# Expert weights loaded once per expert into a ring, and found by a register, in a two-layer transformer kernel

## The chip, the cores and the metric

The kernel is one program on one core of a Trainium2 chip, with one launch. Its metric is device time in microseconds (us): 1152.88 in the median of three runs, 1151.72 to 1153.59.

## The reference

The reference runs six sublayers over x, 16 sequences of 64 tokens with 256 features: cross-attention, self-attention, a dense set of experts, cross-attention, a linear recurrence, and a last block of causal attention and a mixture of experts. Only the last part, the mixture, is touched by the change:

```python
logits = x @ router_w + router_b
topv, topi = jax.lax.top_k(logits, TOP_K)                  # 2 of 8 experts for each token
topw = jax.nn.softmax(topv, axis=-1)
h1 = jnp.einsum('bsd,edf->ebsf', x, W1) + b1[:, None, None, :]   # 256 -> 1024
h2 = jnp.einsum('bsd,edf->ebsf', x, W2) + b2[:, None, None, :]
h = h2 * jax.nn.silu(h1)
eo = jnp.einsum('ebsf,efd->ebsd', h, W3) + b3[:, None, None, :]  # 1024 -> 256
return jnp.einsum('bse,ebsd->bsd', comb, eo)
```

The 1024 tokens make 2048 choices. The reference's own inputs send 294, 110, 257, 457, 201, 310, 210 and 209 of them to experts 0 to 7.

## The kernel before

The five engines run programs of their own and meet at semaphores. The stages stand in the order of the sublayers; a stage is a loop over eight tiles of 128 tokens or over 16 sequences. The last stages are called `ssm` (the recurrence), `rope`, `la` (the causal attention) and the mixture.

**Splitting the weights.** Matmuls of the mixture are in fp16, with each operand split into a high and a low part: `split_product` (lines 486 to 491) makes three matmuls of one product, high by high, high by low, low by high. The weights of an expert are 12 pieces of 128 by 512. Through the stages `sa`, `ffn`, `xa1` and `la`, GpSimd splits the 96 pieces of all experts (`split_piece`, lines 1238 to 1250). SyncE loads the pieces and stores the halves to HBM, as `w_parts` (lines 397 to 427).

**Routing.** After `la`, VectorE finds each token's two experts and counts them. The tokens of an expert are put into blocks of 128 rows: an expert's blocks lie one behind another, in the order of the experts, and their count is the expert's tokens over 128, rounded up. There are always 23 blocks (`BLOCKS`); the inputs above fill 3, 1, 3, 4, 2, 3, 2 and 2, which is 20, and the three left are empty and count as the last expert's. `owner` (line 1839) holds each block's expert and is told of by the semaphore `routed` at 2; `slots` (line 1849) holds each choice's row, at 3. GpSimd then scatters the rows into `x_rows` with 16 indirect DMAs (lines 1398 to 1404).

**The block loop.** For each block SyncE reads the expert's number from `owner` into a register and loads that expert's 12 split pieces, 3 MB, into one of three places of `arena`, and the biases beside them (`load_weights`, lines 433 to 438). The place is `b % 3`, so the same weights are loaded again for each block of an expert. The load for block b+3 goes out when block b has been summed (lines 451 to 454). TensorE (lines 933 to 981) takes for each block, in this order: the transposes of the next block's rows (`turn_block`, 4 matmuls), the two projections up (`hidden`, 32 products, 96 matmuls with 128 columns), and the projection down of the block before (`down`, 8 products, 24 matmuls with 256 columns). In `hidden` the weights are the stationary operand, in `down` the moving one. All addresses in this loop are constants, since the place of the weights follows from b. ScalarE applies silu (line 1197) and copies the sums out (line 1186), VectorE multiplies and splits (lines 1880 to 1889), and SyncE stores the block's rows. At the end GpSimd gathers each token's two rows (line 1409) and VectorE adds them.

`arena` also holds the weights of the earlier stages: the first place of the ring lies under those of `xa0` and `sa`, the second under `sa`, `ffn` and `xa1`, the third under `xa1`, `ssm`, `four` and `la`.

Some earlier loops of TensorE are loops on the chip (`skewed`, lines 93 to 102), and matmuls in them have addresses that depend on the loop's counter: in `ffn` (line 820) the moving operand, the same two addresses in all 32 matmuls of a tile, and in the cross-attentions (line 548) two addresses in four matmuls.

## Time and profile before

| | |
|---|---|
| median of three runs | 1152.88 us (1151.72 to 1153.59) |
| the profiled execution's own time | 1152.05 us |
| its span | 1150.2 us |
| PE (TensorE matmuls) busy | 842.4 us, 73% |
| PEld (TensorE weight loads) busy | 692.3 us, 60% |
| DVE (VectorE) busy | 613.4 us, 53% |
| ACT (ScalarE) busy | 477.1 us, 41% |
| POOL (GpSimd) busy | 394.1 us, 34% |
| HBM read, written | 126.12 MB, 34.34 MB |

The profile is one execution. Its span runs from the first instruction to the last. Matmuls overlap, so a matmul's duration is longer than the distance from its start to the next one's. An engine's name with a q (PEldq, SPq) is its sequencer: register operations, semaphore waits, branches and the issue of DMAs, which do not count as busy. FUSED_REGOPS and ALU_OP are register arithmetic, TENSOR_LOAD reads a number from SBUF into a register. Times are counted from the span's start. The block loop takes from 856.7 to about 1122.6 us.

### The profile page before, as it was taken

Reading aid. Unit: us, or ns where it says so; the run is one execution under the profiler, and the core shown is the slowest. Engines: PE = TensorE matmul, PEld = TensorE weight load, DVE = VectorE, ACT = ScalarE, POOL = GpSimd, SP = SyncE. Lnnn points to the kernel's source line nnn. Section 1 sums busy time; section 2 is a strip of 40 time slices with the busy share of each in tenths; the row PEclk is TensorE's granted clock in tenths of the full one; section 3 lists DMA queues with packets and bytes.
Section 4 is the critical chain, followed back from the end, with each engine's and each line's share of the span. In section 5 each row is a group of like instructions: output and inputs, shape, how many; then the busy total and the mean of one; then the engine's idle time right before and its main releaser. Section 6 shows DMA issues by size and latency. Waiting matters only on the chain.

```text
span 1150.2 us, 25357 instructions
## 1 busy us (share of the span) xinstructions
PE 842.4 (73%) x8692; PEld 692.3 (60%) x8692; DVE 613.4 (53%) x1647; ACT 477.1 (41%) x1715; POOL 394.1 (34%) x577
## 2 busy tenths in 40 slices
PE   2898898699578878988875635775548887688880
PEld 1666665588448766666654514563438877677870
DVE  2477777578546745565563765764314434334342
ACT  1565665356427645565651013664003222222220
POOL 3355655534457453344336323223340000000005
PEclk9999999889789989999995657876558888888885
DMA  7111114523323344334324002111287778887754
GB/s 304 47 47 55 46 46 152 188 76 112 111 73 129 103 135 138 101 102 146 117 74 146 0 0 93 38 38 53 66 326 283 264 264 304 301 303 257 261 208 114
DMA packets 90183, 161.63 MB, mean 141 GB/s; under 512 B 9841, under 2 KB 23921, under 8 KB 89329
## 3 DMA queue, kind: packets, MB, share of 16 engines
q1 hardware_dynamic: 88560, 156.30, 39.5%
q0 software_dynamic: 1536, 4.20, 1.2%
q8 instruction: 53, 0.87, 0.3%
q14 instruction: 34, 0.27, 0.1%
HBM read 126.12 MB, written 34.34 MB: 140 GB/s over the span
## 4 chain that ended last, share of the span: by engine, by line
PE 38%; DVE 14%; ACT 14%; DMA 14%; issue 9%; POOL 8%; SPq 1%; DVEq 1%; POOLq 0%; ACTq 0%; another core or an unknown queue 0%
DMA kbuf<-in_b 11%; ACT probs L1088 5%; PE ps L489 4%; PE ps L490 4%; PE ps L491 4%; PE ps L820 4%; PE ps L526 3%; ACT probs L1047 3%; PE ps L569 3%; PE ps L585 2%; DVE stat L1426 2%; DMA ctx_t<-in_ctx 2%; ACT probs L1038 2%; PE ps L538 2%; PE ps L618 1%
## 5 line engine op out<-in xcount | busy, mean ns | idle before, releaser
L489 PE MATMUL ps<-qbuf,arena 128*128 128x128 f16 x736 | 148.3, 240 | 50.7 <-DMA kbuf<-in_b 50.1
L490 PE MATMUL ps<-qbuf,arena 128*128 128x128 f16 x736 | 148.1, 240 | 0.0
L491 PE MATMUL ps<-qbuf,arena 128*128 128x128 f16 x736 | 147.5, 240 | 0.0
L1880 DVE SCALAR_TENSOR_TENSOR probs<-ps,kbuf,ctx_t 128x128 f32<-128x128 f32 x184 | 51.8, 345 | 172.9 <-ACT ctx_t L1197 172.9
L1218 POOL TENSOR_TENSOR var<-mv,half 128x1 f32<-128x1 f32 x64 | 12.6, 196 | 312.2 <-DVE mv L1427 226.0
L1197 ACT ACTIVATE ctx_t<-ps,kbuf 128x128 f32<-128x128 f32 x184 | 52.6, 368 | 153.6 <-PE ps L491 153.6
L1250 POOL TENSOR_TENSOR piece_out<-piece_in,piece_out 128x512 f16<-128x512 f32 x96 | 113.2, 1179 | 7.7
L489 PEld LDWEIGHTS ps<-qbuf,arena 128*128 128x128 f16 x736 | 80.7, 110 | 52.8 <-DMA kbuf<-in_b 51.9
L1409 POOL DMA_INDIRECT pt<-y_rows,neg x16 | 15.3, 959 | 280.0 <-DMA y_rows<-vbuf 275.4
L1275 POOL TENSOR_TENSOR probs<-probs,gp 128x512 f32<-128x512 f32 x64 | 81.4, 1304 | 52.3 <-ACT probs L1038 52.3
L569 PE MATMUL ps<-pack_const,probs 128*128 128x128 f32 x512 | 77.4, 288 | 28.8 <-DVE vbuf L1468 11.3
L569 PEld LDWEIGHTS ps<-pack_const,probs 128*128 128x128 f32 x512 | 57.7, 145 | 52.9 <-DVE vbuf L1468 13.1
L491 PEld LDWEIGHTS ps<-qbuf,arena 128*128 128x128 f16 x736 | 80.8, 110 | 0.0
L490 PEld LDWEIGHTS ps<-qbuf,arena 128*128 128x128 f16 x736 | 80.6, 110 | 0.0
L526 PE MATMUL ps<-ctx_t,arena 128*128 128x256 f32 x256 | 66.3, 404 | 7.7 <-DMA ctx_t<-in_ctx 5.5
L1249 POOL CAST piece_out<-piece_in 128x512 f16<-128x512 f32 x96 | 60.0, 625 | 34.1 <-DMA piece_in<-in_w 32.8
L1475 DVE COPY pt<-ps 128x512 f32<-128x512 f32 x64 | 44.3, 692 | 47.6 <-PE ps L569 47.5
L1038 ACT ACTIVATE probs<-probs,mx 128x256 f32<-128x256 f32 x128 | 63.2, 496 | 12.6 <-DVE mx L1500 12.6
L538 PE MATMUL ps<-arena,ctx_t 128*128 128x256 f32 x256 | 63.5, 390 | 0.0
L1047 ACT ACTIVATE probs<-ps,mx 128x256 f32<-128x256 f32 x128 | 58.7, 492 | 8.7 <-DVE mx L1511 8.7
L820 PE MATMUL ps<-xt_all,arena 128*128 (+1 forms) x512 | 61.2, 282 | 0.0
L526 PEld LDWEIGHTS ps<-ctx_t,arena 128*128 128x128 f32 x256 | 48.3, 199 | 20.8 <-issue 13.0
(229 smaller groups left out, 2085.2 us busy)
## 6 DMA issues: line engine op xcount, KB each, us to landing
arena<-w_parts SPq DMA_DIRECT2D x23, 3072.0 KB, 10.7
piece_in<-in_w SPq DMA_DIRECT2D x96, 256.0 KB, 2.8
w_parts<-piece_out SPq DMA_DIRECT2D x96, 256.0 KB, 2.1
ctx_t<-in_ctx SPq DMA_DIRECT2D x32, 256.0 KB, 2.7
x_rows<-piece_out SPq DMA_DIRECT2D x1, 2944.0 KB, 16.7
qbuf<-x_rows SPq DMA_DIRECT2D x23, 128.0 KB, 9.4
y_rows<-vbuf SPq DMA_DIRECT2D x23, 128.0 KB, 9.7
arena<-in_xa SPq DMA_DIRECT2D x2, 1282.0 KB, 7.2
```

Of the source, the lines that this page charges most:

```text
L489: pe.matmul(dst, a[0], b[0], start=first, stop=False)
L490: pe.matmul(dst, a[0], b[1], start=False, stop=False)
L491: return pe.matmul(dst, a[1], b[0], start=False, stop=final)
L526: last = pe.matmul(AB[:, hf * KEYS:(hf + 1) * KEYS], wk[:, k, hf * P:(hf + 1) * P], c[:, k, :], start=k == 0, stop=k == DC - 1)
L538: last = pe.matmul(AB[:, 512 + kt * D:512 + (kt + 1) * D], c[:, k, kt * P:(kt + 1) * P], wv[:, k, :], start=k == 0, stop=k == DC - 1)
L569: last = pe.transpose(AB[:, o:o + P], pr[:, 2 * c + n, kt * P:(kt + 1) * P], ident)
L820: last = pe.matmul(S[:, o:o + P], we[:, k, e, hh * P:(hh + 1) * P], XT[:, k, bass.ts(i, P)], start=k == 0, stop=k == DC - 1)
L1038: act.activation(p, p, ACT.Exp, bias=mx[:, s * HEADS + n:s * HEADS + n + 1], scale=-1.0, accum_out=ssum[:, s * HEADS + n:s * HEADS + n + 1])\
L1047: last = act.activation(probs[:, s * 2048 + n * KEYS:s * 2048 + (n + 1) * KEYS], S[:, o:o + KEYS], ACT.Exp, bias=mx[:, s * HEADS + n:s * H ...
L1249: chain.link(pool.tensor_copy(both[:, 0:PIECE], src))
L1250: pool.tensor_tensor(both[:, PIECE:], src, both[:, 0:PIECE], ALU.subtract).then_inc(piece_split, 1)
L1275: pool.tensor_tensor(p, p, gw, ALU.mult).then_inc(g["weighted"].sem, 1)
```

## The change

The loads of the weights go from SyncE, one per block, to GpSimd, one per expert, in expert order. The first two are issued before `la`, the third after it, the other five when the last block of the expert three before has been summed; GpSimd reads which block that is from `ends_of`. When a load has landed, GpSimd raises `weights_ready`. SyncE keeps the loads of the biases, one per block. The place of a block's weights is no more b % 3 but its expert's number modulo 3, which is known only at run time: VectorE works out the first column of that place for each block (`place_of`), and TensorE reads the expert's number and the column into registers (`find_weights`) and addresses every slice of the weights from there. The semaphore `summed` becomes one of the shared ones, with the same meaning.

```diff
+        weight_cols = arena[:, :].bitcast(F16)
...
+        place_of, ends_of = neg[:, 24:48].bitcast(I32), neg[:, 48:56].bitcast(I32)
...
@@ SyncE
-            for s in range(2):
-                sp.wait_ge(piece_stored[s], 16 * EXPERTS * PIECES // 2)
             sp.wait_ge(routed, 2)
-            def load_weights(b):
+            def load_bias(b):
                 e = sp.value_load(owner[0:1, b:b + 1], min_val=0, max_val=EXPERTS - 1)
-                src = w_parts[bass.ds(e * PIECES, PIECES), :, :].rearrange("j p n -> p j n")
-                sp.dma_start(ring[b % RING], src).then_inc(weights_in[b % RING], 16)
                 bias = t["b12"][bass.ds(e, 1), :, :].rearrange("e p n -> (e p) n")
-                sp.dma_start(block_bias[:, b % RING, :], bias).then_inc(weights_in[b % RING], 16)
+                sp.dma_start(block_bias[:, b % RING, :], bias).then_inc(bias_in[b % RING], 16)
...
@@ TensorE
-            def hidden(b):
-                pe.wait_ge(weights_in[b % RING], 32 * (b // RING + 1))
+            def find_weights(b):
+                e = pe.value_load(owner[0:1, b:b + 1], min_val=0, max_val=EXPERTS - 1)
+                at = pe.value_load(place_of[0:1, b:b + 1], min_val=0, max_val=(RING - 1) * 2 * PIECES * PIECE)
+                return e, weight_cols[:, bass.ds(at, 2 * PIECES * PIECE)]
+
+            def hidden(b, e, weights):
+                pe.wait_ge(weights_ready, e + 1)
...
-                                wt = [ring[b % RING][:, j, part * PIECE + at:part * PIECE + at + P] for part in range(2)]
+                                wt = [weights[:, (2 * j + part) * PIECE + at:(2 * j + part) * PIECE + at + P]
+                                      for part in range(2)]
...
-                    wd = [ring[b % RING][:, j, part * PIECE + at:part * PIECE + at + D] for part in range(2)]
+                    wd = [weights[:, (2 * j + part) * PIECE + at:(2 * j + part) * PIECE + at + D] for part in range(2)]
...
+            pe.wait_ge(routed, 2)
             turn_block(0)
+            held = {}
             for b in range(BLOCKS + 1):
                 if b + 1 < BLOCKS:
                     turn_block(b + 1)
                 if b < BLOCKS:
-                    hidden(b)
+                    held[b] = find_weights(b)
+                    hidden(b, *held[b])
                 if b >= 1:
-                    down(b - 1)
+                    down(b - 1, held[b - 1][1])
...
@@ GpSimd
+            def load_expert(e):
+                for s in range(2):
+                    pool.wait_ge(piece_stored[s], 16 * (e + 1) * PIECES // 2)
+                    pool.sem_inc(pool_passed, 1)
+                pool.dma_start(ring[e % RING], w_parts[e * PIECES:(e + 1) * PIECES, :, :].rearrange("j p n -> p j n"))\
+                    .then_inc(weights_in[e % RING], 16)
+
+            hold(pool, G["xa1"]["resid"], TILES)
+            load_expert(0)
+            load_expert(1)
             if "la" in RUN:
                 inner("la")
+            hold(pool, G["la"]["xt"], TILES)
             hold(pool, G["la"]["row_lo"], TILES)
+            load_expert(2)
...
+            for e in range(RING):
+                pool.wait_ge(weights_in[e], 16)
+                pool.sem_inc(weights_ready, 1)
+            for e in range(RING, EXPERTS):
+                before = pool.value_load(ends_of[0:1, e - RING:e - RING + 1], min_val=0, max_val=BLOCKS)
+                hold(pool, G["blocks"]["summed"], before)
+                pool.sem_inc(pool_passed, 1)
+                load_expert(e)
+                pool.wait_ge(weights_in[e % RING], 16 * (e // RING + 1))
+                pool.sem_inc(weights_ready, 1)
...
@@ VectorE, between owner and place
-            dve.tensor_scalar(owner[:, :], route[:, 96:120], float(EXPERTS - 1), None, ALU.min).then_inc(routed, 1)
+            owners, third, sixth = route[:, 96:120], route[:, 592:616], route[:, 616:640]
+            slot_cols = float(2 * PIECES * PIECE)
+            chain.link(dve.tensor_scalar(owners, owners, float(EXPERTS - 1), None, ALU.min))
+            chain.mark(dve.tensor_copy(owner[:, :], owners))
+            chain.mark(dve.tensor_copy(ends_of[:, :], ends))
+            chain.mark(dve.tensor_scalar(third, owners, float(RING), -RING * slot_cols, ALU.is_ge, ALU.mult))
+            chain.link(dve.tensor_scalar(sixth, owners, float(2 * RING), -RING * slot_cols, ALU.is_ge, ALU.mult))
+            chain.link(dve.tensor_tensor(third, third, sixth, ALU.add))
+            dve.scalar_tensor_tensor(out=place_of[:, :], in0=owners, scalar=slot_cols, in1=third,
+                                     op0=ALU.mult, op1=ALU.add).then_inc(routed, 1)
+            dve.wait_ge(routed, 2)
```

ScalarE and VectorE wait for `bias_in` where they waited for `weights_in`.

## Rows read from the trace of the kernel before

**Rows 1.** The page: the costliest group, and the issues of the weights' loads.
```profile
L489 PE MATMUL ps<-qbuf,arena 128*128 128x128 f16 x736 | 148.3, 240 | 50.7 <-DMA kbuf<-in_b 50.1
...
arena<-w_parts SPq DMA_DIRECT2D x23, 3072.0 KB, 10.7
```

**Rows 2.** Waits, 800 to 1150 us: who waited for whom, total, times, longest.
```profile
PE ps L489 <- DMA kbuf<-in_b: 50.1, 10, 5.5
```

**Rows 3.** The chain that ended last, block loop: start, us, what.
```profile
872.44 0.27 SPq L434
872.73 0.15 SPq L434
873.16 0.38 SPq L436
873.73 11.58 DMA kbuf<-in_b
885.35 0.29 PE ps L489
...
1087.31 0.26 SPq L434
```

**Rows 4.** TensorE's matmuls of one block in order of time: start, us.
```profile
909.25 0.29 PE L489 MATMUL ps<-qbuf,arena 128*128 128x128 f16 x1 [4.74 <-DMA kbuf<-in_b]
909.33 0.31 PE L490 MATMUL ps<-qbuf,arena 128*128 128x128 f16 x1
...
914.34 0.31 PE L489 MATMUL ps<-qbuf,arena 128*128 128x128 f16 x1
914.45 0.31 PE L490 MATMUL ps<-qbuf,arena 128*128 128x128 f16 x1
...
914.79 0.22 PE L491 MATMUL ps<-qbuf,arena 128*128 128x128 f16 x1
914.84 0.22 PE L489 MATMUL ps<-qbuf,arena 128*128 128x128 f16 x1
...
917.19 0.27 PE L489 MATMUL ps<-arena,pt 128*128 128x256 f16 x1
917.30 0.27 PE L490 MATMUL ps<-arena,pt 128*128 128x256 f16 x1
```

**Rows 5.** Line 820 (ffn) and line 548 (cross-attentions), whole span: ns min/median/max.
```profile
L820 PE MATMUL ps<-xt_all,arena x512: 271/275/421, 336.2 to 414.0; 128*128 x128, 128*128 128x128 f32 x43
L820 PEldq FUSED_REGOPS  x12: 46/46/51, 355.7 to 406.9; - x12
...
L548 PEldq FUSED_REGOPS  x24: 46/51/52, 59.0 to 564.2; - x24
...
  issue: 6.5, 16
```

**Rows 6.** Lines 98, 548, 519 and 85, TensorE's sequencer, 102.3 to 103.3 us.
```profile
L98 PEldq FUSED_REGOPS  x1: 41/41/41, 102.4 to 102.4; - x1
...
L548 PEldq FUSED_REGOPS  x2: 51/51/51, 102.5 to 102.6; - x2
...
L519 PEldq FUSED_REGOPS  x1: 42/42/42, 102.7 to 102.7; - x1
...
L85 PEldq FUSED_REGOPS  x2: 42/46/51, 102.8 to 103.1; - x2
L85 PEldq EVENT_SEMAPHORE  x1: 51/51/51, 103.2 to 103.2; - x1
L85 PEldq ALU_OP  x1: 36/36/36, 103.3 to 103.3; - x1
```

**Rows 7.** Line 434, whole span: SyncE's read of a number from SBUF.
```profile
L434 SPq TENSOR_LOAD <-neg x23: 262/275/503, 827.2 to 1095.5; - x23
L434 SPq FUSED_REGOPS  x23: 152/152/173, 827.7 to 1095.9; - x23
L434 SPq SEQ_ASSERT  x23: 18/18/33, 827.9 to 1096.1; - x23
```

**Rows 8.** Windows: PE, PEld, DVE, ACT, POOL busy, granted clock, DMA share, GB/s.
```profile
140.00:160.00 20.00, 17.82 (x162) 12.89 (x165) 14.11 (x44) 12.31 (x40) 10.76 (x12) 1.00 0.18 52
...
720.00:740.00 20.00, 14.82 (x181) 12.73 (x175) 14.32 (x32) 13.21 (x67) 3.35 (x5) 0.83 0.09 28
...
908.00:932.00 24.00, 19.15 (x248) 18.44 (x248) 8.98 (x24) 6.32 (x20) 0.00 (x0) 0.86 0.79 279
```

**Rows 9.** The chain that ended last, before and after the block loop.
```profile
826.83 0.18 DVE neg L1839
827.17 0.24 DVE kbuf L1846
...
829.16 1.22 POOL x_rows L1403
...
834.23 0.30 issue
834.54 0.97 POOL x_rows L1403
...
848.58 4.53 DMA x_rows<-probs,neg
853.13 2.10 DMA qbuf<-x_rows
...
856.73 0.26 PE ps L489
...
1116.89 0.38 ACT ctx_t L1197
...
1119.73 0.28 PE ps L489
1122.56 0.39 ACT vbuf L1186
...
1143.92 2.95 DMA pt<-y_rows,neg
```

**Rows 10.** GpSimd around `la`, in order of time, with its idle time before.
```profile
703.39 1.16 POOL L1250 TENSOR_TENSOR piece_out<-piece_in,piece_out 128x512 f16<-128x512 f32 x1
729.65 0.19 POOL L1218 TENSOR_TENSOR var<-mv,half 128x1 f32<-128x1 f32 x1 [25.09 <-ACT junk L1110]
...
812.32 1.15 POOL L1250 TENSOR_TENSOR piece_out<-piece_in,piece_out 128x512 f16<-128x512 f32 x1
```

More of the change, by code:

```diff
@@ L309, in build @@
             "rope": signals(each(TILES, "squared rstd roped turned xt")),
+            "blocks": signals({"summed": BLOCKS}),
             "la": signals({**inner_counts, **each(TILES, "shifted squared summed_up row_hi row_lo")}),
@@ L327, in build @@
         routed, placed, ranked, scattered = sem("routed"), sem("placed"), sem("ranked"), sem("scattered")
-        weights_in = [sem(f"weights_in{s}") for s in range(RING)]
+        weights_in, bias_in = ([sem(f"{n}_in{s}") for s in range(RING)] for n in ("weights", "bias"))
+        weights_ready = sem("weights_ready")
         rows_in = [sem(f"rows_in{s}") for s in range(AHEAD)]
@@ L331, in build @@
             sem(n) for n in ("block_turned", "block_x", "block_hidden", "block_silu", "block_gated"))
-        hid_hi, hid_done, summed, out_taken = (sem(n) for n in ("hid_hi", "hid_done", "block_summed", "block_taken"))
+        hid_hi, hid_done, out_taken = (sem(n) for n in ("hid_hi", "hid_done", "block_taken"))
         out_stored = [sem(f"out_stored{s}") for s in range(2)]
@@ L442, in load_rows @@
                   .then_inc(rows_in[b % AHEAD], 16)
-            hold(sp, G["la"]["resid"], TILES)
-            for b in range(RING - 1):
-                load_weights(b)
+            for b in range(RING):
+                load_bias(b)
             sp.wait_ge(scattered, 16 * 2 * TILES)
@@ L449, in _ @@
                 load_rows(b)
-            load_weights(RING - 1)
             for b in range(BLOCKS):
-                sp.wait_ge(summed, b + 1)
+                hold(sp, G["blocks"]["summed"], b + 1)
                 if b + RING < BLOCKS:
-                    load_weights(b + RING)
+                    load_bias(b + RING)
                 if b + AHEAD < BLOCKS:
@@ L960, in hidden, with down @@
                     last.then_inc(hidden_done, 1)
-            def down(b):
+            def down(b, weights):
                 pe.wait_ge(hid_done, 2 * (b + 1))
@@ L967, in down @@
                     j, at = 8 + f // 2, (f % 2) * D
-                    wd = [ring[b % RING][:, j, part * PIECE + at:part * PIECE + at + D] for part in range(2)]
+                    wd = [weights[:, (2 * j + part) * PIECE + at:(2 * j + part) * PIECE + at + D] for part in range(2)]
                     h = [hid[:, b % 2, part, f * BLOCK:(f + 1) * BLOCK] for part in range(2)]
                     last = split_product(block_sums[b % 2], h, wd, f == 0, f == FT - 1)
-                last.then_inc(summed, 1)
+                last.then_inc(G["blocks"]["summed"].sem, 1)
             pe.wait_ge(made, 5)
+            pe.wait_ge(routed, 2)
             turn_block(0)
+            held = {}
             for b in range(BLOCKS + 1):
@@ L1182, in take_sums @@
             def take_sums(b):
-                act.wait_ge(summed, b + 1)
+                hold(act, G["blocks"]["summed"], b + 1)
                 if b >= 2:
@@ L1192, in _ @@
                 if b < BLOCKS:
-                    act.wait_ge(weights_in[b % RING], 32 * (b // RING + 1))
+                    act.wait_ge(bias_in[b % RING], 16 * (b // RING + 1))
                     for f in range(FT):
@@ L1870, in _ @@
             for b in range(BLOCKS):
-                dve.wait_ge(weights_in[b % RING], 32 * (b // RING + 1))
+                dve.wait_ge(bias_in[b % RING], 16 * (b // RING + 1))
                 hi, lo = hid[:, b % 2, 0, :], hid[:, b % 2, 1, :]
                 if b >= 2:
-                    dve.wait_ge(summed, b - 1)
+                    hold(dve, G["blocks"]["summed"], b - 1)
                 for hf in range(2):
```

## The prediction, written before the kernel was run

> **What bounds the kernel now.** The page's groups come first: the three matmul lines of `split_product` (489 to 491) are the costliest, and the idle time ahead of them is put down to a DMA. The landing named is that of the biases, but they are issued right behind the weights, 3072 KB that take 10.7 us [rows 1]. The waits show that this idle time comes in 10 pieces of about 5 us [rows 2], and the chain shows the pattern: SyncE reads the expert, issues the load, 11.6 us pass until the landing, TensorE starts, and after two blocks it begins again [rows 3]. From 872.44 to 1087.31 there are nine such pairs, so a pair takes 23.87 us and a block 11.94. The loop is bound by the loads.
>
> What would a block cost without the wait? The timeline of a block has the answer [rows 4]. After the wait the clock is at the lower of its two levels: starts are 0.107 us apart for some 50 matmuls (909.25 to 914.45), and then 0.056. With 256 columns at the high level they are 0.107 apart. A block at the high level is 96 x 0.056 + 24 x 0.107 + 4 x 0.056 = 8.17 us. The pair agrees: 23.87 - 5.0 of waiting - 50 x 0.051 of low clock = 16.3, or 8.2 a block. So up to 3.8 us a block, 75 us in all, lie in the loads that the change removes, and the question is what is late next.
>
> **TensorE's addresses.** This is the step that decides. Today every address in the loop is a constant. After it, each slice of the weights has an address that its sequencer works out from a register. What that takes, line 820 shows [rows 5]: six tiles run in a loop on the chip, each with 32 matmuls (two passes each in the rows) at two different register addresses, and there are 12 FUSED_REGOPS, one for each different address in a tile; matmuls with the same address share it. In line 548 it is two for four matmuls. In the changed block `hidden` has 32 products with a high and a low slice, 64 different addresses, and `down` has 8 products with two, 16 more. That makes 80 register operations a block where there were none.
>
> Their duration of 0.051 us [rows 5] isn't their price. In a stretch where TensorE's sequencer waits for little, its eight operations start at 102.4, 102.5, 102.6, 102.7, 102.8, 103.1, 103.2 and 103.3 [rows 6]: 0.9 us over seven steps, 0.13 a step, with a few matmuls passed on in between. And the array feels it: before line 548's matmuls TensorE sat idle 16 times for 6.5 us, 0.4 us each, with nothing to wait for but issue [rows 5]. I take 0.127 us an operation, just under the mean of 0.129, since two of the seven steps aren't plain ones. A product of `hidden` then costs the sequencer 2 x 0.127 = 0.254 us, and the array only 3 x 0.056 = 0.168. In `down` it is 0.254 against 3 x 0.107 = 0.321, and the array decides there; but what the sequencer gains in it (8 x 0.067 = 0.5 us) it spends in the next step, while the array waits. So the block's time is the sequencer's sum:
>
> - 80 addresses x 0.127 = 10.16.
> - `find_weights`: two reads from SBUF. A read by SyncE is TENSOR_LOAD 0.275, the range check 0.152, the assertion 0.018, and with the gaps about 0.57 from its start to the next operation (starts at 827.2, 827.7 and 827.9) [rows 7]. Two: 1.14.
> - Expert + 1 for the wait, and the double waits of `turn_block`, `hidden` and `down`: five operations of 0.1, 0.5.
>
> Sum 11.8 us a block, where 11.94 stood, except that the first three blocks of today have their weights early and run at 8.2.
>
> Bounds: an operation costs at least its own 0.051, which leaves the array in charge (8.2 to 9.3 a block with the reads), and at most, by the widest reading of the seven steps, 0.14. For a read, 0.43 (its durations alone) to 0.65 (the first one, with 0.503). The block: 8.2 to 13.1 by the ends of both; the likely part is 11.0 to 13.1. The Trainium skill, "DMA: Bandwidth & Descriptors", section "Latency and other measured facts", gives a floor of about 600 ns for a `tensor_load`, where this trace has 0.275 on SyncE; if it held on TensorE, two reads would add 0.65 a block, some 15 us in all, an estimate from that page.
>
> **The clock.** [...] The first block starts at the low level as today; its first 16 products cost 0.321 instead of 0.254, 1.1 us.
>
> **The loop.** 23 x 11.8 = 271.4. Less 1.3, since turning and reading for block 0 stand ahead of the first matmul; plus 1.1 of low clock; plus 1.5 at the end, where the last two `down` are bound by the array (0.6 each) and, with one `down` of 2.6 us beside them, 0.3 is left of the 2.9 us that the last block's silu and split take (1116.89 to 1119.73) [rows 9]. 272.7 us. Today: 856.73 to 1122.56 [rows 9], 265.8. The loop gets 6.9 longer.
>
> **VectorE's six new operations** (seven for one) stand before `slots`, and so before the scatter. At the 0.18 of line 1839 with the gap of 0.03 to 0.05 [rows 9], 6 x 0.22 = 1.3 us, on the path. Bounds 1.0 to 1.8.
>
> **SyncE** no longer has 6 MB in flight during the scatter. The last scatter takes 4.53 us to land beside them; the gather at the end, alone, 2.95 [rows 9]. Less 1.6; bounds 0 to 3. SyncE's own reads and bias loads go on and are nobody's wait: a block takes 11.8, they take 1.5.
>
> **GpSimd's loads.** How long it is busy writing one load's descriptors no row shows. A load has 1536 rows, an indirect DMA 128, and that one keeps it 0.97 us [rows 9]: between 0.97 and 12 x 0.97 = 11.6. I take the upper end, and it still costs nothing. Loads 0 and 1 come before `la`, whose first steps on GpSimd are only splits, after which it idles 25.09 us until 729.65 [rows 10]; 2 x 11.6 = 23.3 fits. Without that cover it would be up to 23 us. Behind them wait the splits of 14 pieces, which nobody needs before expert 6. Load 2 begins at 813.5, when GpSimd has nothing to do until 829.16 [rows 9, 10]. In the loop the tightest is expert 3: its load may start when block 2 is summed and is needed at block 7, over three blocks or 35 us later, against 11.6 + 10.7. Later ones have four or five blocks.
>
> Sum: 1152.05 (the profiled execution) + 6.9 + 1.3 - 1.6 = 1158.7. The median of the runs is 0.8 above the profiled one, which makes 1159.5: **1160 us**.
>
> **The rivals.**
>
> *The register work runs beside the array* (faster). The array's queue could be full enough, or the operations overlap with the matmuls around them, and the loop is the array's again. For it: the duration is 0.05, and in line 820 the matmuls run on closely once started. Against it: the 16 idle pieces of line 548, and that each address is used by the very next matmul. The block would be 8.2 plus some 0.6 of the reads, 8.8: 23 x 8.8 + 2.6 + 3.1 = 208, 58 us less than 265.8, and the kernel about 1095. It decides from a step of 0.123 us down: there 80 steps and 1.64 make 11.5, and 23 x 11.5 is today's loop. That this is only 0.004 below my value is why the chances are spread. The Trainium skill, "Advanced Engine Details and Errata", section "Sequencer Loop", says that other engine instructions can be read and queued while the sequencer's own code executes; taken alone that rule speaks for this rival.
>
> *The sequencer is slower than that, or the clock falls* (slower still). Straight code, a costlier read on TensorE, or matmuls that themselves take longer to pass on with a register in their address. At 0.14 a step and 0.9 a read a block is 13.5: 23 x 1.7 = 39 more, 1199. With a clock at 0.83 like `la`'s the array still keeps up in `hidden` (0.2 against 0.254), so only a lasting low level would hurt.
>
> *GpSimd's loads cost more than 11.6 us each* and hold `la`'s first rstd: at twice that, 46.5 - 25.1 = 21 late, 1181.
>
> *The loads come late, so that the ring doesn't do what it says*: with 35 us for 22, almost nothing speaks for it. If `weights_ready` were late by one load each time, 5 x 10.7, 1210.
>
> **Chances.** Forecast's mechanism with 11.0 to 13.1 a block: 66% (of it 48 slower, 10 within the bound, 8 faster). Register work mostly hidden, 8.2 to 11.0 a block: 22%. Slower sequencer or clock: 8%. GpSimd or the ring: 4%. A change of this kernel can be told from none at about 0.2%, 2.3 us. So faster 30%, same 10%, slower 60%. The forecast's own range is 1141 to 1190; to hold the time eight times in ten it takes in the nearer part of the hidden case: 1125 to 1195.
>
> **What the changed profile would show.** FUSED_REGOPS of TensorE in lines 489 to 491 or `split_product`'s callers, 80 a block; idle pieces of TensorE before each product put down to issue and none to the weights' DMA; starts of the first matmuls of two products about 0.25 apart in `hidden` and 0.32 in `down`; two TENSOR_LOADs a block; DMA share in the loop down from 0.79 [rows 8] to about a third; a clock of 1.00; GpSimd's first rstd in `la` where it was. The forecast is wrong if products in `hidden` start 0.17 apart, or if TensorE waits for `weights_ready`.

## The result, and the profile after

The changed kernel takes 1168.82 us in the median of three runs (1165.48 to 1170.63), against 1152.95 for the kernel before beside it (1151.72 to 1153.59): a ratio of 1.0135, with a 95% interval of 1.0105 to 1.0165. A fourth run took 1980.03 us, for a reason that isn't known, and is left out. The forecast was 1160. So it is slower, as forecast, but by 16 us (by the interval 12 to 19) instead of 7. The profiled execution took 1170.63 us, its span is 1168.8, 18.6 longer than the span before.

First the page of the changed kernel: groups (busy, mean ns | idle before), DMA issues (KB each, us to landing) and the HBM total.

```profile
HBM read 78.94 MB, written 34.34 MB: 97 GB/s over the span
...
L487 PE MATMUL ps<-qbuf,arena 128*128 128x128 f16 x736 | 168.3, 229 | 18.0 <-ACT qbuf L1187 11.0
L489 PE MATMUL ps<-qbuf,arena 128*128 128x128 f16 x736 | 168.2, 229 | 0.0
...
L1406 POOL DMA_DIRECT2D arena<-w_parts x8 | 8.6, 1076 | 172.2 <-PE ps L489 157.1
...
arena<-w_parts POOLq DMA_DIRECT2D x8, 3072.0 KB, 13.6
```

The 50.7 us for which TensorE waited on loads in [rows 1] are gone, and so are 47 MB of reading: 8 loads where there were 23. A load costs GpSimd 1.08 us of its own time. Yet the loop did not get shorter. The chain of waits of the changed kernel says where its ends are (start, us, what):

```profile
828.86 0.19 DVE kbuf L1870
829.07 0.18 DVE neg L1871
...
831.11 0.19 DVE neg L1888
831.33 0.82 issue
832.15 1.08 POOL x_rows L1422
...
851.26 2.42 DMA x_rows<-probs,neg
853.69 1.99 DMA qbuf<-x_rows
...
858.05 0.28 PE ps L487
...
1141.28 0.39 ACT vbuf L1193
```

From the first product of the loop at 858.05 to ScalarE's last copy at 1141.28 it is 283.2 us; before it was 856.73 to 1122.56, 265.8 [rows 9]. So 17.4 of the 18.6 us are in the loop. It begins 1.3 later. The rest of the program after it is as long as before (27.5 and 27.6).

TensorE in the loop, in order of time (start, us). Two products of `down`, the turning of the next block, then the first products of `hidden`, and below them some from the middle:

```profile
890.27 0.27 PE L487 MATMUL ps<-arena,pt 128*128 x1
890.38 0.27 PE L488 MATMUL ps<-arena,pt 128*128 x1
890.49 0.27 PE L489 MATMUL ps<-arena,pt 128*128 x1
890.59 0.27 PE L487 MATMUL ps<-arena,pt 128*128 x1
...
891.58 0.39 PE L936 MATMUL ps<-half_ident,qbuf 128*128 128x128 f16 x4
892.73 0.23 PE L487 MATMUL ps<-qbuf,arena 128*128 128x128 f16 x1 [0.77 <-ACT qbuf L1187]
...
895.04 0.23 PE L487 MATMUL ps<-qbuf,arena 128*128 128x128 f16 x1
895.11 0.22 PE L488 MATMUL ps<-qbuf,arena 128*128 128x128 f16 x1
895.17 0.23 PE L489 MATMUL ps<-qbuf,arena 128*128 128x128 f16 x1
895.29 0.23 PE L487 MATMUL ps<-qbuf,arena 128*128 128x128 f16 x1
...
895.54 0.23 PE L487 MATMUL ps<-qbuf,arena 128*128 128x128 f16 x1
...
895.82 0.23 PE L487 MATMUL ps<-qbuf,arena 128*128 128x128 f16 x1
```

Products of `hidden` start at 895.04, 895.29, 895.54 and 895.82: 0.25 us apart, and now and then 0.28, where the array needs 0.17. Within one, the three matmuls stand 0.07 and 0.06 apart and then there is a gap of 0.12. In `down` they start 0.32 apart (890.27 to 890.59), which is the array's own pace. Ahead of the first product the array stands idle for 0.77 us. The profile names ScalarE's copy there, but by the program this block's copy was made one block earlier. What lies there is the two reads and the waits on TensorE's sequencer: the first read of this block starts at 891.09, the first address operation at 892.63. They are these (line 487 and the line of the first read; op, count: ns min/median/max, first and last start):

```profile
L487 PEldq FUSED_REGOPS  x919: 46/46/51, 858.2 to 1140.2; - x184
...
  issue: 29.7, 44
...
L941 PEldq TENSOR_LOAD <-neg x22: 297/303/312, 866.5 to 1125.3; - x22
L941 PEldq FUSED_REGOPS  x22: 151/151/151, 866.9 to 1125.7; - x22
L941 PEldq SEQ_ASSERT  x22: 18/18/18, 867.1 to 1125.9; - x22
```

The 22 reads of line 941 from 866.5 to 1125.3 give the block's time at once: 258.8 / 21 = 12.32 us. (All block times below are from such rows.) Address operations are 919 in line 487, 184 in line 488 and 736 in line 489, which with the very first, at 858.0 and so ahead of this view's window, is 1840, or 80 a block. Taken one by one, starts of two of them are 0.124 us apart whether one matmul stands between them or two, and about every eighth interval is longer, by 0.03 to 0.17, so that the mean is 0.132. From the start of a read to the next operation it is 0.65 to 0.69 us, 0.66 in the mean. Added up from start to start, the sequencer's records fill the block: 10.57 us for the 80 address operations, 1.32 for the two reads, 0.43 for the waits and the addition of 1.

Windows of the changed kernel (columns as in [rows 8]):

```profile
884.00:908.00 24.00, 22.48 (x243) 18.04 (x243) 8.98 (x24) 6.30 (x20) 1.08 (x1) 1.00 0.10 25
908.00:932.00 24.00, 22.48 (x243) 17.98 (x242) 8.98 (x24) 6.30 (x20) 1.06 (x1) 1.00 0.79 279
```

The DMA engines are at rest or, while one load runs, as busy as before, and TensorE's work is the same in both windows: the loads hold up nothing. The clock is at the high one of its two levels in both, where it was 0.86 from 908 to 932 before [rows 8]; that bought nothing, because the array isn't the bound. "PE busy" rose from 19.15 to 22.48 of 24 us while fewer matmuls were run, since the records of matmuls overlap, and gaps of 0.06 us between their starts vanish in them. A busy share of 94% is here no sign of an array at its limit.

### The profile page after: what moved, and what is told of

Same layout as the page of the kernel before. It is cut to its first block, busy times and chain, and to the rows that moved or that the text cites. A ratio compares the mean times of both kernels' runs of the same rounds, so it can differ in the third digit from the quotient of the medians.

```text
span 1168.8 us, 27352 instructions
## 1 busy us (share of the span) xinstructions
PE 899.8 (77%) x8692; PEld 704.1 (60%) x8692; DVE 611.8 (52%) x1653; ACT 475.9 (41%) x1715; POOL 401.6 (34%) x585
## 4 chain that ended last, share of the span: by engine, by line
PE 48%; ACT 15%; DVE 14%; issue 10%; POOL 8%; DMA 3%; DVEq 1%; SPq 0%; POOLq 0%; ACTq 0%; another core or an unknown queue 0%
PE ps L487 10%; PE ps L489 6%; ACT probs L1095 6%; PE ps L488 5%; PE ps L818 3%; PE ps L524 3%; ACT probs L1054 3%; PE ps L567 3%; PE ps L583 2%; DVE stat L1455 2%; DMA ctx_t<-in_ctx 2%; ACT probs L1045 2%; PE ps L536 2%; PE ps L616 2%; POOL rstd L1226 1%
## 5 line engine op out<-in xcount | busy, mean ns | idle before, releaser
L487 PE MATMUL ps<-qbuf,arena 128*128 128x128 f16 x736 | 168.3, 229 | 18.0 <-ACT qbuf L1187 11.0
L489 PE MATMUL ps<-qbuf,arena 128*128 128x128 f16 x736 | 168.2, 229 | 0.0
L488 PE MATMUL ps<-qbuf,arena 128*128 128x128 f16 x736 | 162.3, 221 | 0.0
L487 PEld LDWEIGHTS ps<-qbuf,arena 128*128 x736 | 71.2, 97 | 46.4 <-issue 23.3
L567 PEld LDWEIGHTS ps<-pack_const,probs 128*128 128x128 f32 x512 | 58.3, 146 | 53.3 <-DVE vbuf L1497 13.1
L489 PEld LDWEIGHTS ps<-qbuf,arena 128*128 x736 | 71.2, 97 | 13.9 <-issue 2.0
L488 PEld LDWEIGHTS ps<-qbuf,arena 128*128 x736 | 73.4, 100 | 0.0
L1406 POOL DMA_DIRECT2D arena<-w_parts x8 | 8.6, 1076 | 172.2 <-PE ps L489 157.1
L818 PEld LDWEIGHTS ps<-xt_all,arena 128*128 128x128 f32 x512 | 60.6, 199 | 0.3 <-ACT scratch L1141 0.2
```

What stands on the lines that cost most here:

```text
L487: pe.matmul(dst, a[0], b[0], start=first, stop=False)
L488: pe.matmul(dst, a[0], b[1], start=False, stop=False)
L489: return pe.matmul(dst, a[1], b[0], start=False, stop=final)
L567: last = pe.transpose(AB[:, o:o + P], pr[:, 2 * c + n, kt * P:(kt + 1) * P], ident)
L818: last = pe.matmul(S[:, o:o + P], we[:, k, e, hh * P:(hh + 1) * P], XT[:, k, bass.ts(i, P)], start=k == 0, stop=k == DC - 1)
```

## The experiments

The theory on trial (A): with registers in its addresses TensorE is bound by its sequencer, whose time for a block is a sum over operations, and the new loads cost nothing. The rivals are in the expectations. Where an edit uses constants for places or experts, they are those that the reference's own inputs give: blocks 0 to 2 are of expert 0, block 3 of expert 1, and so on. A line of dots in an edit or a view stands for lines left out.

**Constant addresses, no reads** (the loads' part of the change alone):

```diff
+            owners_of = [0] * 3 + [1] + [2] * 3 + [3] * 4 + [4] * 2 + [5] * 3 + [6] * 2 + [7] * 5
+            def fixed_weights(b):
+                at = (owners_of[b] % RING) * 2 * PIECES * PIECE
+                return owners_of[b], weight_cols[:, at:at + 2 * PIECES * PIECE]
...
-                    held[b] = find_weights(b)
+                    held[b] = fixed_weights(b)
```

> The changed kernel with the routing of these inputs written in: addresses and the expert that a block waits for are constants, both reads of TensorE are gone; loads, ring and queues as changed. Theory A (TensorE's sequencer sets the block, with 80 address operations, two reads and the waits): without them the array sets it, 8.2 us a block as in the kernel before after its wait, and the loop falls from 283 to some 195 us: kernel 1080 to 1090 us. Rival B (the block got longer through the new loads, the queue of GpSimd or the ring): the loop stays at 270 to 285 us, kernel 1155 to 1170. Rival C (the loads come late once blocks are short): idle time of TensorE ahead of experts 3 to 7 with the weights' DMA behind it, kernel above 1100.

Measured: 1075.55 us (1073.98 to 1078.13), ratio to the kernel before 0.9314 (0.9281 to 0.9348). The ring and its loads are worth 79 us; everything that was lost, 93 us against the changed kernel, is on TensorE's side. Rivals B and C fall. The window:

```profile
908.00:932.00 24.00, 24.00 (x365) 23.16 (x363) 12.97 (x35) 8.87 (x29) 1.02 (x1) 1.00 0.70 246
```

365 matmuls where there were 243, next to a load that is running.

**Both reads, constant addresses:**

```diff
-                    held[b] = find_weights(b)
+                    held[b] = (find_weights(b)[0], fixed_weights(b)[1])
```

> The changed kernel with both reads of TensorE and the wait on the expert that was read, but with constant addresses: 0 address operations instead of 80. Theory A: a block costs the sequencer 1.3 of reads and some 0.6 of other operations, which it partly has in hand while the array works; the block is 8.2 (all hidden) to 9.5 (reads in full on the array): loop 195 to 225, kernel 1085 to 1115. Rival D (the reads stall TensorE for much longer than their records, and are most of what the forecast missed): block over 10, kernel above 1130.

Measured: 1075.06 us (1073.74 to 1078.04), ratio 0.9304 (0.9273 to 0.9335), block 8.17. The reads are hidden altogether: TensorE's sequencer does its 1.3 us of reading while the array works off what is queued. Rival D falls.

**High parts by register, low parts constant,** in `hidden` and in `down`: 40 address operations a block.

```diff
-                                wt = [weights[:, (2 * j + part) * PIECE + at:(2 * j + part) * PIECE + at + P]
+                                wt = [weights[part][:, (2 * j + part) * PIECE + at:(2 * j + part) * PIECE + at + P]
...
-                    held[b] = find_weights(b)
+                    e, moved = find_weights(b)
+                    held[b] = (e, (moved, fixed_weights(b)[1]))
```

> The changed kernel with the weights' high parts addressed by the register and the low parts by constants: 40 address operations instead of 80. Theory A (each operation costs 0.124 from start to start, and is hidden while a product's operations are shorter than its 0.168 in the array): sequencer 40 x 0.124 + 1.3 + 0.6 + stalls, below the array's 8.2; block 8.2 to 9.5, kernel 1085 to 1115. Rival E (a fixed cost for every matmul whose address comes from a register, linear in their number): half of the loss, block about 10.3, kernel about 1125. Rival F (the cost comes with the first register address in a product, not with their number): block near 12.3, kernel above 1160.

Measured: 1075.49 us (1071.07 to 1077.51), ratio 0.9304 (0.9266 to 0.9343), block 8.20. Forty operations cost nothing, the next forty 93 us. That is a maximum of two sums and not a price for each; rivals E and F fall. TensorE of this kernel, in `hidden`:

```profile
894.99 0.22 PE L487 MATMUL ps<-qbuf,arena 128*128 128x128 f16 x1
895.04 0.22 PE L488 MATMUL ps<-qbuf,arena 128*128 128x128 f16 x1
895.10 0.22 PE L489 MATMUL ps<-qbuf,arena 128*128 128x128 f16 x1
895.15 0.22 PE L487 MATMUL ps<-qbuf,arena 128*128 128x128 f16 x1
```

One operation a product, 0.124, is less than the product's 0.16 to 0.17 in the array, and the gaps are gone.

**The kernel before, with addresses by a register** (its loads as they were, one for each block into place b mod 3; one read a block, from a table that holds b mod 3):

```diff
+            def find_weights(b):
+                at = pe.value_load(place_of[0:1, b:b + 1], min_val=0, max_val=(RING - 1) * 2 * PIECES * PIECE)
+                return weight_cols[:, bass.ds(at, 2 * PIECES * PIECE)]
...
-                                wt = [ring[b % RING][:, j, part * PIECE + at:part * PIECE + at + P] for part in range(2)]
+                                wt = [weights[:, (2 * j + part) * PIECE + at:(2 * j + part) * PIECE + at + P]
+                                      for part in range(2)]
```

> The kernel before, with a load for every block in the ring as it was, but with the addresses of TensorE by a register that is read once a block: the register part of the change alone. Theory A: the sequencer needs 80 x 0.124 + 0.64 for one read + 0.6 + 0.6 of stalls = 11.8 a block, beside loads that allow one block in 11.94; the two overlap and do not add, so the block is 11.9 to 12.3 and the kernel 1155 to 1170, as slow as the whole change. Rival G (waiting for loads and register work add up): two blocks in 23.5 + 5, kernel above 1200. Rival B (registers are hidden, the new loads cost): as before, 1153.

Measured: 1168.73 us (1164.63 to 1169.88), ratio 1.0111 (1.0073 to 1.015). The registers alone take all of the gain away. The block is 12.25 us. With one read the sequencer needs 11.6 (measured below), and TensorE's waits of this kernel say what is on top:

```profile
PE ps L491 <- DMA kbuf<-in_b: 13.4, 15, 2.0
```

15 waits for loads, 13.4 us, 0.58 a block. So two limits near each other don't overlap fully: a late load stops the sequencer at its wait too, and this time isn't made up. One block shows it, first with the sequencer's wait, then with the first address operation behind it:

```profile
L956 PEldq EVENT_SEMAPHORE  x1: 51/51/51, 937.5 to 937.5; - x1
...
L491 PEldq FUSED_REGOPS  x1: 42/42/42, 939.7 to 939.7; - x1
```

In the changed kernel the two start 0.11 us apart in 20 of 22 blocks, and never more than 0.26. Here it is 2.2, and the biases issued behind this block's weights, on one semaphore with them, landed at 939.68. Over the 22 blocks it is 0.11 to 2.19 us, 0.82 in the mean, or 0.71 a block on top of 11.6, which makes 12.3. That the kernel is as slow as the changed one is therefore chance: one read less and the waits for loads come out alike. Rival G, which would add the loads' whole waiting, falls, and so does B.

**Thirty-two more address operations and a third read:** the second product of high parts takes its address from a second register that holds the same number.

```diff
+                again = pe.value_load(place_of[0:1, b:b + 1], min_val=0, max_val=(RING - 1) * 2 * PIECES * PIECE)
+                return e, [weight_cols[:, bass.ds(v, 2 * PIECES * PIECE)] for v in (at, again)]
...
+                                wt = [weights[w][:, (2 * j + part) * PIECE + at:(2 * j + part) * PIECE + at + P]
+                                      for w, part in ((0, 0), (1, 0), (0, 1))]
+                                pe.matmul(S[:, o:o + BLOCK], wt[0], xt[0][k], start=k == 0, stop=False)
+                                pe.matmul(S[:, o:o + BLOCK], wt[1], xt[1][k], start=False, stop=False)
+                                last = pe.matmul(S[:, o:o + BLOCK], wt[2], xt[0][k], start=False, stop=k == DC - 1)
```

> The changed kernel with 32 more address operations a block (the second product of high parts in hidden reads its address from a second register, which holds the same number) and a third read. Theory A (once the sequencer is the bound, every operation costs its 0.124 and the stalls come with the number of instructions): 12.32 + 32 x 0.124 + 0.64 + some 0.3 of stalls = 17.2 us a block, 4.9 x 23 = 113 longer than the changed kernel: 1275 to 1290. Rival E (cost follows the distinct weights, not the operations): as the changed kernel, 1170 to 1185.

Measured: 1277.6 us (1276.97 to 1278.22), ratio 1.1071 (1.1052 to 1.1089), 109 above the changed kernel; block 17.08 (22 reads from 869.4 to 1228.0). Less the read's 0.66 it is 4.10 / 32 = 0.128 us an operation. Rival E, by which the cost follows the distinct weights, falls: the same number from a second register costs an operation of its own.

**One read less:** the wait for the loads is against a constant, `place_of` is still read.

```diff
-                e = pe.value_load(owner[0:1, b:b + 1], min_val=0, max_val=EXPERTS - 1)
+                e = owners_of[b]
```

> The changed kernel without the read of the expert on TensorE; the wait for the loads is against a constant that fits these inputs, everything else by register. Theory A (reads add to the sequencer's sum): the block gets 0.64 of the read and 0.1 of the addition shorter, 11.6 us, 23 x 0.74 = 17 less than the changed kernel: 1150 to 1156. Rival H (reads are hidden, as they were where addresses are constant): no difference, 1165 to 1172.

Measured: 1151.14 us (1148.46 to 1152.78), ratio 0.9978 (0.9967 to 0.999), block 11.59, 0.73 less. The same read that cost nothing beside constants costs its full 0.66 here (and the addition 0.09): rival H falls, and that is what "bound by the sequencer" means.

**Fifty-six operations,** in runs of four products with one operation and four with two, the rest, `down` too, as in the kernel with 40:

```diff
+                                wt = [weights[part * (1 - f % 2)][:, (2 * j + part) * PIECE + at:(2 * j + part) * PIECE + at + P]
```

> The kernel with high parts by register and low parts constant, but the low parts of hidden by register again for the odd one of every two column tiles: 56 address operations a block, in runs of 4 products with one operation and 4 with two. Theory A with a deep queue (the sequencer runs ahead in one run what it loses in the next): 56 x 0.124 + 1.3 + 0.6 + 0.4 = 9.2 us a block, and the kernel 1075 + 23 x 1.0 = 1098. With a queue too short to carry anything over: each run costs its own larger term, 16 x 0.168 + 16 x 0.262 + 2.6 + 1.9 = 11.4 a block, kernel 1148. Rival E (linear from zero in their number): 8.2 + 56/80 x 4.1 = 11.1, 1141.

Measured: 1100.5 us (1097.7 to 1104.29), ratio 0.9559 (0.9535 to 0.9583), block 9.28. The sum decides (9.2 was expected), not the dearer run: the sequencer puts ahead in one stretch what it lacks in the next. From 56 to 80 operations the block grows by 3.04, 0.127 each, and a straight line through the two is 2.16 + 0.127 x; with the third read it gives 17.0 for 112, where 17.08 was measured. The line is good for a forecast of such a block, but its two parts aren't those of the work. The sequencer's records, added up as above, are 0.132 us for an address operation (0.133 with 56 of them, 0.131 with 112), 0.66 for a read, and 0.4 to 0.5 for the rest. Where the array's 8.2 is more, it decides.

**Branching on the place,** no address operations, for any routing:

```diff
+            def by_place(at, work):
+                width = 2 * PIECES * PIECE
+                with pe.If(at == 0):
+                    work(weight_cols[:, 0:width])
+                with pe.Else():
+                    with pe.If(at == width):
+                        work(weight_cols[:, width:2 * width])
+                    with pe.Else():
+                        work(weight_cols[:, 2 * width:3 * width])
...
-                    hidden(b, *held[b])
+                    by_place(at, lambda weights: hidden(b, e, weights))
...
-                    down(b - 1, held[b - 1][1])
+                    by_place(held[b - 1][1], lambda weights: down(b - 1, weights))
```

> A version for any routing without address operations: TensorE branches on the place it has read, three variants of hidden and of down with constant addresses. Two comparisons and jumps for each of hidden and down. Theory A (only the operations per product cost): a jump empties the array's queue for some 1 to 2 us twice a block, of which part is hidden: block 8.2 to 11, kernel 1080 to 1140. Rival I (instructions after a jump have to be fetched anew and come slowly): block over 11.5, kernel above 1150.

Measured: 1185.06 us (1181.72 to 1194.31), ratio 1.0297 (1.0255 to 1.034), slower than either kernel; the block is 13.02. The time is the one of rival I. The comparisons and jumps of line 947, and TensorE's waits:

```profile
L947 PEldq COMPARE_BRANCH  x64: 63/226/7127, 853.7 to 1147.9; - x64
...
PE ps L487 <- issue: 44.8, 15, 6.3
```

Half of them take 0.23 us or less, some take several, up to 7.1. The page counts 1.61 MB of instructions fetched by their DMA queue, 1.00 in the changed kernel. In the trace all 20 branches of over 1.5 us, 60 us together, overlap a packet of that queue, and of the 88 shorter ones of lines 947 and 950 only 22 do. That these times are the fetching of the code jumped to is the likely reading; the runs show that the two coincide, and not that one causes the other.

**Half by register, for any routing.** With 40 operations free, half of the weights may sit at places that are known. The high parts stay in the ring by expert; the low parts, 1.5 MB, are loaded for every block into place b mod 3, as all were before.

```diff
             def load_bias(b):
                 e = sp.value_load(owner[0:1, b:b + 1], min_val=0, max_val=EXPERTS - 1)
+                src = w_parts[bass.ds(e * PIECES, PIECES), :, PIECE:2 * PIECE].rearrange("j p n -> p j n")
+                sp.dma_start(ring[b % RING][:, :, PIECE:2 * PIECE], src).then_inc(bias_in[b % RING], 16)
...
-                pool.dma_start(ring[e % RING], w_parts[e * PIECES:(e + 1) * PIECES, :, :].rearrange("j p n -> p j n"))\
+                pool.dma_start(ring[e % RING][:, :, 0:PIECE],
+                               w_parts[e * PIECES:(e + 1) * PIECES, :, 0:PIECE].rearrange("j p n -> p j n"))\
```

> A version for any routing: the high parts of the weights stay in the ring by expert, loaded once by GpSimd and addressed by the register; the low parts are loaded by SyncE for every block into the place b mod 3 as in the kernel before, and addressed by constants. 40 address operations a block, and 1.5 MB of load a block instead of 3. Theory A: sequencer below the array's 8.2; the load of 1.5 MB takes about half of 10.7 plus a second, 6 to 7 us, and is hidden in 8.2: block 8.2 to 8.8, kernel 1075 to 1095. Rival C2 (half rows of 1 KB move more slowly, or the load of the next block starts too late): block 9.5 to 11, kernel 1105 to 1140.

Measured: 1109.98 us (1107.07 to 1112.74), ratio 0.9611 (0.9595 to 0.9628): better than both kernels, and short of the 1075 to 1095. The block is 9.84, as rival C2 had it. Two of GpSimd's loads, and two of TensorE's idle times, in this kernel:

```profile
890.06 1.08 POOL L1414 DMA_DIRECT2D arena<-w_parts  x1 [40.24 <-PE ps L495]
...
932.05 1.02 POOL L1414 DMA_DIRECT2D arena<-w_parts  x1 [26.96 <-PE ps L495]
...
902.91 0.29 PE L493 MATMUL ps<-qbuf,arena 128*128 128x128 f16 x1 [5.24 <-POOLq L1442]
...
944.95 0.28 PE L493 MATMUL ps<-qbuf,arena 128*128 128x128 f16 x1 [4.91 <-POOLq L1442]
```

Each wait ends 12.9 us after GpSimd has issued a load; there are four of 5 us. The profile puts them down to GpSimd, but block 5, which starts at 902.91, is of expert 2, loaded long before. What it waits for is SyncE's loads, issued from 890.0 beside GpSimd's. This is TensorE's sequencer at that wait, and the times to landing of the low parts and of the biases behind them:

```profile
L961 PEldq EVENT_SEMAPHORE  x1: 5407/5407/5407, 897.3 to 897.3; - x1
...
DMA to landing us min/median/max: 11.0/11.0/11.0
...
DMA to landing us min/median/max: 12.1/12.1/12.1
```

In the median the low parts land in 6.6 us and have 8.2; with 1.5 MB more in flight they take 11.0 and come too late. They landed at 901.01. The last 1.7 us, to 902.72, are for the biases, which stand on the same semaphore, though TensorE doesn't use them. The kernel before waits for its biases in the same way: in [rows 3] it is their landing that ends the wait.

**The low parts of `hidden` one block earlier.** They are free when `hidden` of the block is done, and don't have to wait for its `down`:

```diff
             for b in range(BLOCKS):
+                if b + RING < BLOCKS:
+                    sp.wait_ge(hidden_done, 2 * (b + 1))
+                    load_low(b + RING, 0, 8, low_in)
                 hold(sp, G["blocks"]["summed"], b + 1)
                 if b + RING < BLOCKS:
                     load_bias(b + RING)
```

(`load_bias` keeps the four pieces of `down`. `hidden` now waits for `low_in` alone, and `down` for the biases and its own pieces.)

> The version with high parts in the ring by expert and low parts per block, with the low parts in two loads: the 1 MB of hidden is issued when hidden of block b is done, not when its down is summed, and so one block earlier; the 0.5 MB of down stay where they were. Theory A2 (what held the split ring back were low loads with under 1 us to spare, late whenever GpSimd's 1.5 MB ran beside them: 4 waits, 20.6 us, and more of them where records are missing): the waits go, block 8.2 to 8.6, kernel 1075 to 1090. Rival J (bandwidth: both kinds of load together are too much, whenever they are issued): still 1100 to 1110.

Measured: 1078.47 us (1076.89 to 1079.09) against 1152.28, ratio 0.9356 (0.9343 to 0.9369), block 8.25. It is the best version for any routing, 74 us under the kernel before and 3 above the one that knows the routing. Its window:

```profile
908.00:932.00 24.00, 24.00 (x360) 22.94 (x358) 13.47 (x36) 9.34 (x30) 1.02 (x1) 1.00 0.95 310
```

DMA at 0.95 and TensorE without a gap: bandwidth wasn't the limit, so rival J falls. Two things changed at once, the earlier start and what `hidden` waits for, and neither was tried alone. The start was needed in any case: beside GpSimd's load one of 1 MB took 11.0 us (891.82 to 902.82), more than the 8.2 of a block.

## Why the prediction was right in direction and wrong in size

**The bound before and the gain on offer** held. A block without waits was put at 8.17 us; constant addresses gave 8.2, and the 75 us in the loads came out as 79.

**TensorE's addresses** were the step that decides, as forecast. The 80 operations a block are there. The rows of line 548 and of the sequencer at 102 us [rows 5, 6] had told it, and the duration of 0.046 in the same rows would have misled. The rival that hid the register work, which rested on the duration, had 22%. It is half true: with 40 operations the work is hidden wholly (block 8.20), with 80 the sum of the sequencer is simply the longer one (12.32). The Trainium skill, "Advanced Engine Details and Errata", section "Sequencer Loop", says that other engine instructions can be read and queued while the sequencer's own code executes; the first of these two numbers agrees with it, and the second shows where that stops helping.

**The step that failed is the size of the sequencer's sum, above all the term "80 addresses x 0.127 = 10.16".** By the sequencer's records it is 10.57, 0.132 an operation. Most steps are 0.124, but about every eighth is longer, 0.62 us a block together, and the 0.127 holds 0.24 of that. In [rows 6] there is one step of 0.3 among steps of 0.1 (0.23 in the trace), and the prediction took "just under the mean" of all instead of asking what that one was. The second term is "Two: 1.14" for the reads, which measured 1.32. Its 0.57 us a read is right for SyncE, from which it was taken, and TensorE takes 0.66. The "five operations of 0.1, 0.5" are 0.43. So of the 0.52 us between 11.8 and 12.32, 0.41 is in the addresses, 0.18 in the reads, and 0.07 went back. Times 23 the 0.52 is 12.0 us. The ends of the loop gave 1.5 back, so that the loop is 283.2 for a forecast 272.7.

A block forecast to lie beside a nearly equal old one leaves a small difference of two large numbers: 11.8 against 12.32 is 4%, and the change of the kernel came out at twice the forecast. The bounds for the block, 11.0 to 13.1, and the range for the time held it. The direction was a near thing too: with 0.124, the commonest step, the same sum is 80 x 0.124 + 1.64 = 11.56, and the loop within 2 us of the old one. That it came out right rests on a mean of seven steps.

The Trainium skill, "DMA: Bandwidth & Descriptors", section "Latency and other measured facts", gives a floor of about 600 ns for a `tensor_load`. The 0.66 of a read with its check is close to it, but TENSOR_LOAD alone is 0.30 on TensorE and 0.275 on SyncE.

One sign that was named didn't show: the profile has no idle piece of TensorE before each product, because the matmuls' records overlap. The distances between starts, 0.25 in `hidden` and 0.32 in `down`, did.

**The clock** came out as forecast: 0.50 from 858 to 862, and 1.00 from 864 to the end of the loop.

**VectorE's operations and the scatter.** From the expert's minimum (828.86) to the first scatter it is 3.3 us where it was 2.3 from 826.83 [rows 9], 1.0 for a forecast 1.3. The last scatter lands in 2.42 instead of 4.53, 2.1 less for a forecast 1.6. The start of the loop would be 0.7 earlier by this. It is 1.3 later because the stages before were 2.0 later already. This row ends them, for the kernel before, the changed one, the one with constant addresses and the one with 40 operations (POOL in `la`):

```profile
806.50 0.19 POOL L1218 TENSOR_TENSOR var<-mv,half 128x1 f32<-128x1 f32 x1 [3.75 <-ACT junk L1110]
```

```profile
808.51 0.19 POOL L1225 TENSOR_TENSOR var<-mv,half 128x1 f32<-128x1 f32 x1 [3.75 <-ACT junk L1117]
```

```profile
807.10 0.19 POOL L1231 TENSOR_TENSOR var<-mv,half 128x1 f32<-128x1 f32 x1 [3.75 <-ACT junk L1123]
```

```profile
804.07 0.19 POOL L1232 TENSOR_TENSOR var<-mv,half 128x1 f32<-128x1 f32 x1 [3.75 <-ACT junk L1124]
```

The last three have the same loads and the same code up to here, and lie 4.4 us apart, on both sides of the kernel before. So the 2.0 are no effect of the change that can be told from the spread of single executions. Together: 12.0 - 1.5 of the loop, 2.0 of spread, and -0.4 of routing and scatter are the 12 us between the forecast of 1158.7 for the profiled execution and its 1170.63.

**GpSimd's loads** were bounded by 0.97 and 11.6 us and the upper end was taken; the lower was right, at 1.08. It cost nothing, as both ends would have: its first step in `la` was late by no more than those stages.

```profile
731.67 0.19 POOL L1225 TENSOR_TENSOR var<-mv,half 128x1 f32<-128x1 f32 x1 [9.36 <-ACT junk L1117]
```

It had idled 25.09 us here [rows 10] and idles 9.36 now, still waiting for ScalarE. The rival that saw it late is out, and so is the one that saw the ring fail: TensorE never waits for `weights_ready`.

## What to carry to other kernels

On TensorE an address from a register costs its sequencer 0.132 us here. Matmuls in a row with the same slice share one, and the same number out of a second register costs another. The sequencer's work and the array's make a maximum and not a sum: count operations, reads and waits per block and compare with the array's time, and below that they are free. Waiting for a late load is another matter, since the sequencer stands still meanwhile. Here half of the addresses by register and half by constants turned 16 us of loss into 74 of gain, and it keeps the routing free. For a load that must stay, issue it when its own place is free and not when the last reader of the whole block is done, and don't put on its semaphore what the waiting engine doesn't need.

## What the runs showed of the hardware that was not expected

- An address operation (FUSED_REGOPS, 0.046 us long) has the same 0.124 us to the next whether one matmul or two are passed on between them. About every eighth interval is longer, by 0.03 to 0.17 us, in the changed kernel and equally in the one with 112 operations a block, where fewer matmuls stand between them. What it waits for then is open.
- TensorE's queue is deep enough to hide 1.3 us of reads and to even out runs of four products with 0.12 and four with 0.25 us of sequencer work each.
- A branch on TensorE can take microseconds (up to 7.1), and half of those in line 947 take 0.23 us or less. Where the places of the blocks tell the outcome, a comparison that fell through took 0.08 us (853.74) and one that went on to the next place 0.23 (893.31).
- A wait of TensorE's sequencer for a load that is late delays its address operations by as much: up to 2.19 us, 0.71 a block, in the kernel before with registers.
- A 3 MB load of 1536 rows costs GpSimd 1.08 us, hardly more than an indirect DMA of 128 rows (0.97 [rows 9]).
